# Layer 1 of a graph network: edge matrices of block pairs, read from a ranked table on chip, in place of sorted records and row gathers

## The edit

The records, their scatter and the gathers of layer 1 go. The first stage keeps the product with the relation matrices alone. In the second stage each step also takes 36 tiles around one `dst` block, ranks every edge among those with the same pair of blocks (51 buckets: 49 `src` blocks, and loops apart in two), and writes the position in the pair (`f`) and the weight (`w`) of up to 128 edges a pair into an on-chip table, through a product of rank one-hots with the fields. In the fourth stage a step handles one block: for each of its 51 pairs TensorE builds the 128x128 matrix of the pair's edges from two float32 one-hots, ScalarE copies a chunk of three or four such matrices out of PSUM, and TensorE multiplies them with the rows of `acc`, which now holds the input of layer 1; `ps_side` sums over the pairs. The fourteen chunks are spread over the eight expert slots of a step. The expert outputs have one PSUM bank where they had two. A path for edge lists that don't fit the table stands beside it. The diff, cut:

```diff
+BUCKETS = BLOCKS + 2
+BUCKET_STRIDE = 64
+SPLIT, SPLITS = 9, 4
+VISIT = SPLIT * SPLITS
+CHUNK = CH // P
+NCH = 2 * -(-BUCKETS // (2 * CHUNK))
+CHUNK_ENDS = [BUCKETS * c // NCH for c in range(NCH + 1)]
+CHUNKS = [(a, b - a) for a, b in zip(CHUNK_ENDS, CHUNK_ENDS[1:])]
...
+        ps_sum = [ps_seg[0], ps_seg[1], ps_seg[0]]
+        ps_rank, ps_tab = ps_seg[2], ps_y2[1]
+        ps_edge, ps_side = ps_seg[0:2], ps_y2[1]
...
-            def scatter(i, q):
-                wait(pool, c_rec, 4 * (i + 1))
-                hold(pool)
-                for t in range(PASS_TILES):
-                    pool.indirect_dma_start(records, bass.IndirectOffsetOnAxis(ap=place_i[:, q, t:t + 1], axis=0),
-                                            rec_out[:, q, t, :], None).then_inc(c_out[q], 16)
...
-            def table_and_places(b, q, times, scattered, late=None):
-                bucket_onehots(b, 0, c_ob)
-                for c in range(T_CHUNKS):
-                    if c + 1 < NSPLIT:
-                        bucket_onehots(b, c + 1, c_ob)
-                    if c % 2 == 0:
-                        evict(b, q, times, c)
-                    if c < NSPLIT:
-                        place_split(b, c)
-                finish_pass(b, q, scattered, late)
...
+            def table_block(b, q, times):
+                for c in range(0, T_CHUNKS, 2):
+                    evict(b, q, times, c)
...
+            def rank_begin(i):
+                if isinstance(i, int) and i == 0:
+                    dve.wait_ge(f_tiles, 2)
+                    dve.wait_ge(s_cfw, 16)
+                dve.load(first_reg, first_tile[0:1, bass.ds(i, 1)])
+                first = dve.snap(first_reg, min_val=0, max_val=LANE_TILES - VISIT)
+                wait(dve, t_v, SPLITS * i)
+                dve.tensor_scalar(in_block, cfw[:, 0, bass.ds(first, VISIT)], block_base[:, bass.ds(i, 1)], None,
+                                  ALU.subtract).then_inc(t_cl, 1)
+                dve.wait_ge(t_cl, i + 1)
+                wait(dve, t_rank, SPLITS * i)
+                dve.tensor_tensor(in_bucket[:, :, :], iota_b[:, :].unsqueeze(1).broadcast_to([P, VISIT, BUCKETS]),
+                                  in_block.unsqueeze(2).broadcast_to([P, VISIT, BUCKETS]),
+                                  ALU.is_equal).then_inc(t_oh, 1)
+                dve.wait_ge(t_oh, i + 1)
+                return first
...
+            def rank_split(i, k, first):
+                m = SPLITS * i + k
+                tiles = slice(SPLIT * k, SPLIT * (k + 1))
+                totals = ps_rank[:, SPLIT * BUCKETS:(SPLIT + 1) * BUCKETS]
+                dve.wait_ge(t_rank, m + 1)
+                if k + 1 < SPLITS:
+                    dve.tensor_scalar(carried, totals, 1.0 / P, None, ALU.mult).then_inc(t_carry, 1)
+                else:
+                    dve.wait_ge(t_cnt, 2 * i + 2)
+                    dve.tensor_tensor(count_most[:, :], count_most[:, :], totals, ALU.max).then_inc(t_cnt, 1)
+                    dve.tensor_tensor(count_sum[:, :], count_sum[:, :], totals, ALU.add).then_inc(t_cnt, 1)
+                wait(dve, t_pos, m)
+                dve.tensor_tensor(ranked[:, :, :], ps_rank[:, 0:SPLIT * BUCKETS]
+                                  .rearrange("p (t b) -> p t b", b=BUCKETS), in_bucket[:, tiles, :],
+                                  ALU.mult).then_inc(t_take, 1)
+                dve.wait_ge(t_take, m + 1)
+                wait(dve, t_v, m)
+                dve.tensor_reduce(rank[:, tiles], ranked[:, :, :], AX_X, ALU.add).then_inc(t_pos, 1)
+                wait(dve, t_sum, m - 1)
+                for n in range(2):
+                    dve.tensor_tensor(fields[k % 2][:, :, n, :], in_bucket[:, tiles, :],
+                                      cfw[:, 1 + n, bass.ds(first + SPLIT * k, SPLIT)].unsqueeze(2)
+                                      .broadcast_to([P, SPLIT, BUCKETS]), ALU.mult).then_inc(t_in, 1)
+                dve.wait_ge(t_pos, m + 1)
+                dve.wait_ge(t_in, 2 * m + 2)
+                dve.tensor_tensor(at_rank[k % 2][:, :, :], iota_w[:, :].unsqueeze(1).broadcast_to([P, SPLIT, P]),
+                                  rank[:, tiles].unsqueeze(2).broadcast_to([P, SPLIT, P]),
+                                  ALU.is_equal).then_inc(t_v, 1)
+            def rank_end(i):
...
-            regs = [dve.alloc_register(f"window{t}") for t in range(BG)]
-            def add_tiles(i, u):
-                m = STEP_TILES * i + BG * u
-                dve.load(regs, window_of[0:1, bass.ds(m, BG)])
-                starts = [dve.snap(r, min_val=0, max_val=NPAD - WIN) for r in regs]
-                dve.wait_ge(b_mm, BSLOTS * i + u + 1)
-                for t in range(BG):
-                    wait(dve, b_add, m + t)
-                    cols = acc[:, :, bass.ds(starts[t], WIN)]
-                    dve.tensor_tensor(cols, cols, ps_seg[u % 2][:, t * KD * WIN:(t + 1) * KD * WIN]
-                                      .rearrange("p (k w) -> p k w", k=KD), ALU.add).then_inc(b_add, 1)
...
+            def side_onehots(i, c):
+                b0, n = CHUNKS[c]
+                m = NCH * i + c
+                wait(dve, e_built, m - 1)
+                dve.tensor_tensor(side_dst[c % 2][:, 0:n, :], iota_w[:, :].unsqueeze(1).broadcast_to([P, n, P]),
+                                  pair[:, 0, b0:b0 + n].unsqueeze(2).broadcast_to([P, n, P]), ALU.is_equal)
+                for j in range(n):
+                    ins = dve.tensor_scalar(side_src[c % 2][:, j, :], iota_w[:, :], pair[:, 1, b0 + j:b0 + j + 1],
+                                            pair_w[:, b0 + j:b0 + j + 1], ALU.is_equal, ALU.mult)
+                ins.then_inc(e_oh, 1)
...
+            def step1(tile, node, expert):
                 for e in range(EXPERTS):
                     if node is not None:
                         node_work(node, e)
-                    if tiles:
-                        add_tiles(i, e)
-                        prepare_records(i + 1, e)
+                    if tile is not None:
+                        for c in STEP_CHUNKS[e]:
+                            side_ahead(tile, c)
                     if expert is not None and e >= 1:
                         add_expert(expert, e - 1)
-                if tiles:
-                    add_tiles(i, EXPERTS)
...
+            def evict_edges(i, c):
+                b0, n = CHUNKS[c]
+                m = NCH * i + c
+                act.wait_ge(e_built, m + 1)
+                wait(act, e_sum, m - 1)
+                hold(act)
+                act.activation(edge_sum[c % 2][:, 0:n * P], ps_edge[c % 2][:, 0:n * P], ACT.Copy).then_inc(e_out, 1)
...
+            def rank_tiles(i, k):
+                m = SPLITS * i + k
+                pe.wait_ge(t_oh, i + 1)
+                wait(pe, t_take, m)
+                wait(pe, t_cnt, 2 * i + 2)
+                def tiles(a, b):
+                    return in_bucket[:, SPLIT * k + a:SPLIT * k + b, :].rearrange("p t b -> p (t b)")
+                end = (SPLIT + 1) * BUCKETS
+                for d in range(1, SPLIT + 1):
+                    pe.matmul(ps_rank[:, d * BUCKETS:end], ones_bf[:, :], tiles(0, SPLIT + 1 - d),
+                              start=(d == 1), stop=False, skip_group_check=True)
+                ins = pe.matmul(ps_rank[:, 0:SPLIT * BUCKETS], before_bf[:, :], tiles(0, SPLIT), start=False,
+                                stop=(k == 0), skip_group_check=True)
+                if k > 0:
+                    pe.wait_ge(t_carry, (SPLITS - 1) * i + k)
+                    ins = pe.matmul(ps_rank[:, 0:end], ones_bf[:, :],
+                                    carried.unsqueeze(1).broadcast_to([P, SPLIT + 1, BUCKETS]),
+                                    start=False, stop=True, skip_group_check=True)
+                ins.then_inc(t_rank, 1)
+            def table_tiles(i, k):
+                pe.wait_ge(t_v, SPLITS * i + k + 1)
+                if k == 0:
+                    wait(pe, t_tab, i)
+                for t in range(SPLIT):
+                    ins = pe.matmul(ps_tab[:, 0:2 * BUCKETS], at_rank[k % 2][:, t, :],
+                                    fields[k % 2][:, t, :, :].rearrange("p a b -> p (a b)"),
+                                    start=(k == 0 and t == 0), stop=(k == SPLITS - 1 and t == SPLIT - 1))
+                ins.then_inc(t_sum, 1)
...
+            def step0(i):
+                nodes = not (isinstance(i, int) and i == 0)
+                sum_slot(i, 0)
+                rank_tiles(i, 0)
+                sum_slot(i, 1)
+                rank_tiles(i, 1)
+                table_tiles(i, 0)
+                sum_slot(i, 2)
+                rank_tiles(i, 2)
+                table_tiles(i, 1)
+                if nodes:
+                    sums_back(i - 1)
+                rank_tiles(i, 3)
+                table_tiles(i, 2)
+                if nodes:
+                    hidden0(i - 1)
+                table_tiles(i, 3)
+                if nodes:
+                    output0(i - 1)
```

(195 more changed lines are left out.)

675 lines of the change are left out of this document (257 added, 418 removed).

## The program it belongs to

```python
# layer 0: 16 relations, then a routed feed-forward on the upper half of the nodes
transformed = jnp.einsum('ni,rio->rno', layernorm(x), weight)
x = x + segment_sum(transformed[rel_type, src] * norm, dst)
x = x + routed_ffn(layernorm(x))
# layer 1
h = layernorm(x)
side = segment_sum(edge_val[:, None] * h[dst], src)        # 206,250 edges
x = x + leaky_relu((h + side) @ W1.T + b1) + leaky_relu((h * side) @ W2.T + b2)
x = x + experts(layernorm(x))                              # 8 experts, 256 -> 512 -> 256, top 2
```

## Where the time went without the edit

| what | us |
|---|---|
| time, median of 3 (lowest to highest) | 6687.62 (6685.42 to 6690.77) |
| the profiled execution: its span | 6695.6 |
| PE busy in the span | 5080.8 (76%) |
| POOL busy | 4808.5 (72%) |
| DVE busy | 3394.5 (51%) |
| ACT busy | 1046.1 (16%) |
| chain that ended last: POOL | 48% |
| chain that ended last: PE | 34% |
| chain that ended last: issue | 16% |

### One profiled run, no edit

The page is one execution under the profiler, slowest core; times in us unless marked ns, Lnnn a source line. Parts: engine busy times, 40 slices in busy tenths (PEclk is TensorE's granted clock), DMA queues, the critical chain, the costliest instruction groups (busy, mean ns, idle before and its releaser), DMA issues.

```text
span 6695.6 us, 105708 instructions
## 1 busy us (share of the span) xinstructions
PE 5080.8 (76%) x31670; PEld 4266.4 (64%) x31670; DVE 3394.5 (51%) x10988; ACT 1046.1 (16%) x2751; POOL 4808.5 (72%) x4981
## 2 busy tenths in 40 slices
PE   5565565665626777777777774399999999999999
PEld 3222232222316777677777773389999999999998
DVE  8566565665642333333333334556666666666663
ACT  0000000000000111111111111012222222222223
POOL 2777777777777777777777777777777777777760
PEclk9788787888865777777777776589999999999999
DMA  2111111111123333333333332433333333333361
GB/s 111 59 55 67 55 55 55 68 55 67 55 91 103 112 112 112 113 112 112 113 112 112 112 112 55 143 113 114 114 114 109 108 109 108 109 108 109 108 96 16
DMA packets 397405, 629.55 MB, mean 94 GB/s; under 512 B 218474, under 2 KB 280946, under 8 KB 390676
## 3 DMA queue, kind: packets, MB, share of 16 engines
q0 software_dynamic: 212304, 441.24, 24.0%
q10 hardware_dynamic: 21168, 115.61, 4.3%
q1 hardware_dynamic: 163860, 71.89, 4.1%
HBM read 494.70 MB, written 133.65 MB: 94 GB/s over the span
## 4 chain that ended last, share of the span: by engine, by line
POOL 48%; PE 34%; issue 16%; DVE 1%; DMA 1%; POOLq 0%; DVEq 0%; ACT 0%; ACTq 0%; SPq 0%
POOL ring L610 22%; POOL records L588 21%; PE ps_seg L1616 11%; PE ps_y L1603 10%; PE ps_h L1594 10%; POOL records L644 2%; POOL ring L655 1%; PE ps_seg L1571 1%; PE ps_t L1635 0%; DVE onehot L710 0%; PE ps_t L1420 0%; DMA out_x<-w_sb 0%; PE ps_t L1580 0%; PE ps_seg L1511 0%; DMA records<-rec_out,place_i 0%
## 5 line engine op out<-in xcount | busy, mean ns | idle before, releaser
L610 POOL DMA_INDIRECT ring<-table,idx x1617 | 1538.7, 952 | 493.0 <-issue 490.5
L655 POOL DMA_INDIRECT ring<-table,rec_in x1536 | 1470.6, 957 | 539.2 <-issue 467.6
L588 POOL DMA_INDIRECT records<-rec_out,place_i x1452 | 1449.0, 998 | 546.3 <-issue 440.3
L1511 PE MATMUL ps_seg<-onehot,ring 128*128 128x64 f32 x6468 | 965.2, 325 | 267.2 <-DMA ring<-table,idx 267.2
L1511 PEld LDWEIGHTS ps_seg<-onehot,ring 128*128 128x128 f32 x6468 | 957.5, 240 | 277.9 <-DMA ring<-table,idx 275.4
L1616 PE MATMUL ps_seg<-onehot,ring 128*128 128x64 f32 x6144 | 772.2, 281 | 140.6 <-DMA ring<-table,rec_in 139.2
L1616 PEld LDWEIGHTS ps_seg<-onehot,ring 128*128 128x128 f32 x6144 | 757.5, 200 | 148.5 <-DMA ring<-table,rec_in 145.0
L1257 DVE TENSOR_TENSOR acc<-acc,ps_seg 128x128 f32 x1728 | 497.9, 288 | 637.7 <-PE ps_seg L1616 351.3
L1594 PEld LDWEIGHTS ps_h<-hT,arena 128*128 128x128 f32 x6272 | 760.1, 192 | 19.4 <-issue 1.7
L1594 PE MATMUL ps_h<-hT,arena 128*128 128x128 f32 x6272 | 768.1, 276 | 0.7 <-issue 0.7
L1603 PE MATMUL ps_y<-arena,hid 128*128 128x256 f32 x3136 | 765.3, 387 | 4.3 <-DVE w_sb L1230 4.3
(11 more groups left out here) (229 smaller groups left out, 5644.7 us busy)
## 6 DMA issues: line engine op xcount, KB each, us to landing
table<-arena ACTq DMA_DIRECT2D x49, 2048.0 KB, 6.6
ring<-table,idx POOLq DMA_INDIRECT x1617, 2.7
ring<-table,rec_in POOLq DMA_INDIRECT x1536
records<-rec_out,place_i POOLq DMA_INDIRECT x1452
arena<-in_ew SPq DMA_DIRECT2D x2, 4096.0 KB, 20.5
rec_in<-records SPq DMA_DIRECT2D x441, 6.0 KB, 1.8
xa<-in_x SPq DMA_DIRECT2D x49, 128.0 KB
xb<-in_x SPq DMA_DIRECT2D x49, 128.0 KB, 2.1
```

The source lines that it names most:

```text
L588: pool.indirect_dma_start(records, bass.IndirectOffsetOnAxis(ap=place_i[:, q, t:t + 1], axis=0), rec_out[:, q, t, :], None).then_inc(c_out ...
L610: pool.indirect_dma_start(ring[:, s, t, :], None, table0, bass.IndirectOffsetOnAxis(ap=idx[:, s, t:t + 1], axis=0)).then_inc(l0["rows"][s] ...
L655: pool.indirect_dma_start(bring[s][:, t, :], None, table1, bass.IndirectOffsetOnAxis(ap=rec_in[:, s, t, 0:1], axis=0)).then_inc(b_rows[s], 16)
L1511: ins = pe.matmul(ps_seg[s][:, k * WIN:(k + 1) * WIN], ring[:, s, t, k * P:(k + 1) * P], onehot[:, s, t, :], start=(t == 0), stop=(t == TG ...
```

## Timing with the edit

Slower: a run takes 8.4% more time than it did.

| | before | after |
|---|---|---|
| time, us, median of 4 | 6686.91 | 7250.63 (7245.43 to 7253.87) |
| ratio, 95% interval | | 1.0839 [1.0824, 1.0855] |
| span of the profiled execution, us | 6695.6 | 7249.9 |

What follows compares the result with a forecast made beforehand. GpSimd's scatters and gathers were taken to bound the first two stages, PE the fourth; 6,688 - 1,240 + 300 + 1,060 + 265 = 7,073 us, stated as 7,030 because the stalls were least certain, range 6,600 to 7,350.

Steps and rivals of the forecast that it cites:

- The direction: Whole kernel: slower by over 0.2%, chance 0.78; within 0.2%, chance 0.02.
- Six waits a step for ScalarE's copy: Fourth stage: six times a step PE multiplies the chunk just built and waits about 0.9 us for ScalarE's copy; 265 us more.
- The clock: Fourth stage: PE never rests, at a granted clock of 1.00.
- 306 instructions a step come for 144: Fourth stage: 153 matmuls or 306 instructions replace 144 a step, both about 0.122 us each; 1,060 us more.
- First stage, 1,240 us back: First stage: scatters go, PE's table product stays at 15 to 18 us a block, ending near 850 instead of 2,090 us.
- Second stage, 48 us a step, 300 us more: Second stage: PE and VectorE, neither full, wait for each other; 48 us a step against 41.4 us by its gathers.
- The way to the other side: Whole kernel: both stall terms fall away and it takes about 6,500 us; faster by over 0.2% had chance 0.20.
- both stall terms: Second stage's PE and VectorE waits, 300 us more in all, and fourth stage's waits for ScalarE's copies, 265 us.

## Afterwards

### Why the prediction was right in direction and partly wrong in its terms

The forecast was slower, 7,030 us in a range of 6,600 to 7,350 us; 7,250.6 us were measured. The direction came from the right balance, but the largest error was in the term that decided the outcome. That the time came out near is in part luck: the waits of stage 4 cost 364 us more than forecast and the first stage gave back 134 us less, while the matmuls of stage 4 cost 246 us less and the second stage 88 us less.

- **Main cause.** Stage 4, the edges and dense work of layer 1, grew by 1,443 us, more than the 1,106 us that the first stage gave back. 629 us of the 1,443 are TensorE's waits and slow matmuls around ScalarE's copies: with the chunks built ahead of the product before them, and the copies ahead of ScalarE's node work, the kernel took 6,621.5 us, 1.1% less than the kernel before. The order of calls alone turned a small gain into a loss of 8.4%. The other 814 us are mostly the pair matmuls less those of the tiles.
- **Six waits a step for ScalarE's copy, about 0.9 us each, 265 us in all.** This is the step that failed. The mechanism was right, the term was mis-sized: the waits of a step and what follows them cost 12.75 us, 629 us in all. The price of a plain handoff was near: with ScalarE's order alone changed the kernel took 6,927.6 us, and six handoffs were left in a step of 72.1 us, 6.4 us over the step without any, 1.06 us each. Missed was that two of the six copies stand in ScalarE's program behind a square root and an exponential that wait for VectorE. Those waits took 3.19 and 1.89 us, and with the copies put ahead of them they fell to 0.77 and 0.66 us, which gave 323 us. The copy of a chunk built at 5005.6 us starts at 5008.18 us, right after the square root. ScalarE's queue is strictly first in, first out, as the Trainium skill says (PSUM — Partial Sum Buffer, "Engine vs sequencer instructions"), and the trace agrees in this copy. The table loads, one of which stands in that wait, last 1,283 ns each in the trace, the same as the Trainium skill measures (ScalarE: Activation LUTs, "What ACT_TABLE_LOAD costs").
- **The clock.** The forecast kept stage 4 at a granted clock of 1.00. After the 3.19 us without a matmul the granted clock was 0.62 from 5009 to 5013 us, and it was 0.96 over the stage. With only the short waits left it was 1.00. After the next wait of 3.19 us 16 matmuls took 3.57 us, from 5085.90 to 5089.47 us, where the same number takes 1.79 us at the full clock. The Trainium skill tells of two levels, 1.2 and 2.4 GHz, and of a fall after idle time (TensorE: Matmul & The Clock Gate, "What's actually happening"); the trace agrees in these two rates, 3.57 us being twice 1.79 us.
- **306 instructions a step come for 144, at 0.122 us each, 1,060 us more.** With the waits gone 814 us were left of the stage's growth. The counts a step were right and the price too high. 0.122 us was busy time divided by count, and that holds the end of each group, which overlaps the next group; start to start, 16 instructions take 1.79 us, 0.112 us each, so 49 times 306 of them are 1,679 us. For what goes the forecast took 772 us, from a row of 6,144 instructions; 48 steps of 144 are 6,912, and the other 768, which read a second buffer, were left out. Start to start these are 0.108 us apart, 747 us for the 6,912. That leaves 932 us. In the kernel before the stage also held 41 us of idle TensorE, and its first 138 us had a granted clock of 0.52; 432 of these instructions ran there at half rate, an estimated 47 us. So the estimate is 844 us, and 30 us of it stay unexplained. The error of this term hid a part of the other.
- **That these matmuls are the rest of the cost** was borne out for the builds: bfloat16 one-hots on top of both orders took another 368 us off, to 6,253.2 us, with PE busy throughout.
- **First stage, 1,240 us back.** 1,106 us came back. A block took 17.7 us, inside the 15 to 18 us forecast; the old stage had ended at 2,017 us, not at 2,090, and the new one at 911 us, not at 850.
- **Second stage, 48 us a step, 300 us more.** It took 46.2 us a step, 212 us more. The reason given, that VectorE and TensorE wait for each other and GpSimd for them, holds for half of it: GpSimd waited 111 us for its indices. The other half the forecast had at nothing: the gathers themselves took 114 us longer, 1,022 ns each where it was 952. With eight ninths of the fields and rank one-hots left out on VectorE alone, the stage took 2,089 us instead of 2,243 us, the waits were gone and the gathers took 988 ns each.
- **The way to the other side**, 6,500 us if both stall terms fall away, was half tried: with the stalls of stage 4 gone, and the 212 us of the second stage still there, the kernel took 6,621.5 us.

### What to carry to other kernels

Where one engine makes, a second copies and the first consumes, put another piece of the first engine's work between making and consuming: swapping two calls was worth 388 us of 7,250 here. Then look at what stands ahead of the copy in the second engine's own program: a copy behind a small operation that waits for a third engine inherits that wait, and reordering ScalarE alone was worth 323 us. Together the two gave 629 us, less than their sum, as each shortens the same long waits. Price back-to-back matmuls by the distance between starts, not by busy time over count.

### What the runs showed of the hardware

Short waits did not cost the clock: six of 0.66 to 0.77 us in each step left the granted clock at 1.00, while one of 3.19 us, and one of 2.29 us in the kernel that builds first, were followed by matmuls at about half rate. After the 1.89 us wait 12 matmuls took 1.44 us, the full rate.

GpSimd's indirect gathers took 0.95 us of that engine as a rule, but up to 2.63 us in the second stage. Two of them from the timeline of GpSimd, then the operation of VectorE that ran beside the slow one:

```profile
2001.16 0.95 POOL L492 DMA_INDIRECT ring<-table,idx  x1 [0.30 <-issue]
2002.41 2.28 POOL L492 DMA_INDIRECT ring<-table,idx  x1 [0.30 <-issue]
```

```profile
2001.80 2.07 DVE L756 TENSOR_TENSOR arena<-iota_b,arena 128x1836 bf16<-128x1836 bf16 x1
```

The slow one shown overlaps VectorE's long operation on two operands in SBUF. The Trainium skill describes a port pair that the two engines share, held for a full instruction (SBUF — State Buffer, "Terms"). The mean gather rose from 952 to 1,022 ns, over 1,617 gathers 114 us, and fell to 988 ns when VectorE's fields and rank one-hots were cut to a ninth (a rank one-hot from 1.36 to 0.29 us). So VectorE's operations lengthen the gathers; that they do it through the port was not tested apart.
